# A graph kernel with two scatter-add layers: two tables of first sums, window loads and row stores shared out between ScalarE and SyncE

## The chip, the cores and the metric

One Trainium2 chip, one core. The time is the device time of one execution in microseconds; 3 runs of the kernel before have a median of 3468.78 us (3468.38 to 3479.09).

## The reference

Node features x (100000 x 64, fp32) and 50000 edges (src, dst, sorted by dst, with weights w).

```python
msg = relu([x[dst], x[src] - x[dst]] @ W_edge + b_edge)      # 50000 x 64
agg = segment_max(msg, dst)                                  # 0 where a node has no edge
h   = layernorm(x + agg + x @ W_res + b_res)                 # 100000 x 64
ax  = segment_sum(w * h[dst], src)
ax  = sigmoid(alpha) * segment_sum(w * ax[dst], src)
out = layernorm(h + clip(nan_to_num(ax - h), -10, 10))
```

A row of h differs from the plain linear layer only for nodes that have an edge (at most 50000), and the first segment sum is needed only at rows that occur as dst.

## The kernel before

The edges are padded to L = 50176 and worked through in NB = 98 batches of EB = 512 (G = 4 groups of P = 128). The nodes make 98 blocks of 1024, CH = 8 chunks of 128. Every engine has its own program over the batches, written out by hand (`over` unrolls RING = 4 batches), and they meet at semaphores; `after` and `hold` are waits. Buffers are rings of 4 or pairs.

Stage 1 (to about 1040 us) does messages. GpSimd gathers the rows x[src], x[dst] with eight indirect DMAs a batch (L474). TensorE transposes and multiplies (`turn`, `messages`), VectorE takes the running maximum, normalizes and stores finished rows of h to `hrow`; in the same batches TensorE and VectorE do the node layer (`nodes`, stored to `hd`) and look up, for each src, where it stands among the dst (`find`, L1124, gives `tot`). `places` (L852) writes for the edges two small 0/1 matrices of 25 and 33 columns a group; TensorE multiplies them to a histogram (`histogram`, L1133), which tells where the rows of each chunk of 128 nodes begin. VectorE's order in a batch is `roots` (L785, waits for ScalarE's deviation), `steps`, `places` (L856, L858), `finish` (L791, L795), `node`, `norm` with `counts` and the totals (L849), scan. ScalarE's order ends with `relu` (L551, waits for `find`) and `deviation` (L544). ScalarE also issues the DMAs that clear the tables.

Stage 2 (1065 to 1862 us, phase "a") does the first segment sum and packs. For each batch: `up` (L1189) brings rows of h, VectorE scans (L957) so that every edge has its dst row, `back` (L1203) turns, `weigh` multiplies by w, `compare` (L975) finds edges of one group of 128 with the same src, `merge` (L1215) adds them up by matmul so that rows within one add are unique, ScalarE copies the result (`sums_out`, L608), and GpSimd adds it to DRAM with four indirect accumulating DMAs (`add`, L481). Each group g has a table of its own, `axe[g]`, so each of the four adds waits only for the add of its own group one batch before. Beside it the kernel packs h: `spots` (L986) makes selection matrices, `pack` (L1227 to L1229) moves the rows that are the first of their dst together, `take_out` (L614) copies them, and `put` (L616) on ScalarE reads a row number (L619) and stores 256 rows to `packed` (L620), two stores a batch. The stores overlap in DRAM and must land in order, so each waits for the one before it.

Stage 3 (1900 to 3216 us, phase "b") does the second segment sum, and in the same batches spreads the packed rows over all nodes. `load_axe` on SyncE loads 128 KB from each of the four tables; `up` (L1193) adds the four by accumulating matmuls (16 of them, 32 instructions); then scan, compare (here over the whole batch), merge (10 matmuls, 20 instructions) and adds into one table `ax2`, where the adds of a batch wait for all of the last batch's (`b_sc`). For spreading, `load_windows` (L641) on ScalarE loads for each of 8 chunks of nodes a window of 128 packed rows that begins at a row read from `starts` (L644, L645); `windowed` (L995) makes selection matrices, `expand` (L1237, 8 matmuls) places the rows, `match` (L652) copies their marks, `replace` (L1006) blends them into the block of `hd` that SyncE loads and stores again. ScalarE's order in a batch b is `match` of b-2, `sums_out` of b-1, `load_windows` of b+3, and `load_windows(b+3)` waits for the expansion of b-1, whose ring slot it fills.

Stage 4 adds up, clips and normalizes, and writes the output.

## Time and profile before

| | |
|---|---|
| median of 3 runs | 3468.78 us |
| the profiled execution | 3499.77 us |
| its span | 3498.1 us |
| busy: PE, DVE, ACT, POOL | 82%, 59%, 24%, 61% |
| mean granted TensorE clock | 0.708 |
| DMA | 630650 packets, 557.89 MB, 159 GB/s |

PE is TensorE's matmuls, PEld its weight loads, DVE VectorE, ACT ScalarE, POOL GpSimd, SP SyncE; a q behind a name is the engine's queue, in which it waits or issues DMAs. An fp32 matmul stands in the trace as two instructions. A granted clock of 1.00 is 2.4 GHz, 0.50 is 1.2 GHz. A busy share averages over the stages, which have different limits, so the views have to be read stage by stage. A "chain" follows the work that ended last backwards, at each step to what released it.

### The profile page before, as it was taken

Reading aid. Unit: us, or ns where it says so; the run is one execution under the profiler, and the core shown is the slowest. Engines: PE = TensorE matmul, PEld = TensorE weight load, DVE = VectorE, ACT = ScalarE, POOL = GpSimd, SP = SyncE. Lnnn points to the kernel's source line nnn. Section 1 sums busy time; section 2 is a strip of 40 time slices with the busy share of each in tenths; the row PEclk is TensorE's granted clock in tenths of the full one; section 3 lists DMA queues with packets and bytes.
Section 4 is the critical chain, followed back from the end, with each engine's and each line's share of the span. In section 5 each row is a group of like instructions: output and inputs, shape, how many; then the busy total and the mean of one; then the engine's idle time right before and its main releaser. Section 6 shows DMA issues by size and latency. Waiting matters only on the chain.

```text
span 3498.1 us, 69479 instructions
## 1 busy us (share of the span) xinstructions
PE 2874.2 (82%) x15296; PEld 2423.8 (69%) x15296; DVE 2069.7 (59%) x8304; ACT 854.0 (24%) x2460; POOL 2123.1 (61%) x1674
## 2 busy tenths in 40 slices
PE   6777777777868888898985888888888888887998
PEld 5656555555547777787875887888878888786333
DVE  6777767777765554554552444545445444454998
ACT  3444444444440000000000000000000000000999
POOL 7777777777756777777774444444444444444443
PEclk8777777778665555555556777777777777777999
DMA  7777666766656677777775665665656556564997
GB/s 209 211 207 201 203 204 202 205 200 208 198 171 111 112 113 110 115 114 108 116 113 101 138 134 128 141 132 134 139 128 141 132 134 139 130 139 112 293 296 256
DMA packets 630650, 557.89 MB, mean 159 GB/s; under 512 B 377841, under 2 KB 454385, under 8 KB 630594
## 3 DMA queue, kind: packets, MB, share of 16 engines
q1 hardware_dynamic: 283266, 363.69, 37.8%
q0 software_dynamic: 137632, 51.35, 15.5%
q10 hardware_dynamic: 209696, 142.28, 13.8%
q8 instruction: 15, 0.25, 0.0%
q14 instruction: 41, 0.34, 0.0%
HBM read 350.65 MB, written 206.36 MB: 159 GB/s over the span
## 4 chain that ended last, share of the span: by engine, by line
ACTq 24%; POOL 22%; DMA 20%; PE 15%; issue 15%; DVE 3%; ACT 1%; SPq 0%; DVEq 0%; POOLq 0%
POOL early L474 21%; DMA packed<-early 18%; ACTq L644 11%; ACTq L645 9%; PE pQ L1237 4%; PE pX L1237 4%; ACTq L619 3%; DVE eb L1006 1%; PE pQ L1266 1%; PE pX L1268 1%; PE pX L1266 1%; PE pX L1269 1%; PE pQ L1268 1%; PE pQ L1269 1%; ACT em L652 1%
## 5 line engine op out<-in xcount | busy, mean ns | idle before, releaser
L481 POOL DMA_INDIRECT ax<-sums,addi_b x391 | 610.2, 1561 | 744.1 <-ACT sums L608 575.8
L474 POOL DMA_INDIRECT early<-in_x,gidx x782 | 777.2, 994 | 239.0 <-issue 237.4
L481 POOL DMA_INDIRECT axe<-sums,addi_a x391 | 608.8, 1557 | 234.7 <-issue 224.5
L1193 PE MATMUL pB<-ident,middle 128*64 128x128 f32 x3136 | 543.4, 355 | 16.2 <-DMA middle<-axe 16.2
L1193 PEld LDWEIGHTS pB<-ident,middle 128*64 128x64 f32 x3136 | 520.1, 190 | 27.5 <-issue 16.3
L1006 DVE COPY_PREDICATED eb<-em,pX 128x256 f32<-128x256 int32 x98 | 43.2, 440 | 645.4 <-ACT em L652 645.4
L652 ACT ACTIVATE em<-pX 128x4 f32<-128x4 f32 x98 | 17.0, 173 | 1236.1 <-issue 1226.5
L1237 PE MATMUL pX<-ew,et 128*128 128x65 f32 x784 | 140.1, 336 | 208.0 <-DVE eb L1006 208.0
L964 DVE TENSOR_TENSOR vals<-pX,wcol 128x256 f32<-128x256 f32 x196 | 81.6, 416 | 351.3 <-PE pX L1203 351.3
L1237 PEld LDWEIGHTS pX<-ew,et 128*128 128x128 f32 x784 | 126.5, 245 | 218.4 <-issue 218.2
L608 ACT ACTIVATE sums<-pD 128x256 f32<-128x256 f32 x196 | 75.2, 383 | 801.1 <-DMA axe<-sums,addi_a 471.9
L1113 PE MATMUL pD<-wnode,late 65*128 65x64 f32 x1568 | 243.6, 324 | 20.8 <-DMA late<-in_xt 20.8
L1113 PEld LDWEIGHTS pD<-wnode,late 65*128 65x128 f32 x1568 | 241.3, 243 | 22.4 <-issue 20.7
L1124 PE MATMUL pQ<-early 112*128 112x225 f16 x1568 | 245.1, 330 | 3.7
L957 DVE TENSOR_TENSOR_SCAN run<-keep,run,pB 64x512 f32<-64x512 f32 x194 | 245.3, 1264 | 1.2
L1215 PE MATMUL pD<-vals,early 128*128 128x64 f32 x1960 | 239.5, 278 | 0.8 <-DVE vals L964 0.8
L1215 PEld LDWEIGHTS pD<-vals,early 128*128 128x128 f32 x1960 | 226.2, 192 | 17.4 <-issue 17.4
L995 DVE TENSOR_SCALAR et<-upward,ew,origin 128x128 f32<-128x128 f32 x784 | 215.5, 376 | 7.9 <-issue 1.1
L1124 PEld LDWEIGHTS pQ<-early 112*128 112x128 f16 x1568 | 185.8, 123 | 40.6 <-issue 1.7
L502 POOL TENSOR_TENSOR late<-late 128x512 f32<-128x512 f32 x98 | 124.0, 1266 | 140.2 <-DMA late<-ax 92.9
L1227 PE MATMUL pQ<-early 128*128 128x65 f32 x392 | 126.1, 424 | 91.0 <-ACT early L614 90.6
L975 DVE SCALAR_TENSOR_TENSOR early<-srow,scolf,pQ 128x128 f32<-128x128 int32 (+3 forms) x392 | 200.5, 528 | 0.4 <-PE pD L1215 0.4
(170 smaller groups left out, 5279.3 us busy)
## 6 DMA issues: line engine op xcount, KB each, us to landing
srow<-in_src_row SPq DMA_DIRECT2D x294, 256.0 KB, 4.9
middle<-axe SPq DMA_DIRECT2D x392, 128.0 KB
axe<-zero ACTq DMA_DIRECT2D x96, 512.0 KB
ew<-packed ACTq DMA_DIRECT2D x784, 32.5 KB
late<-in_xt SPq DMA_DIRECT2D x98, 256.0 KB, 6.8
hd<-late SPq DMA_DIRECT2D x98, 256.0 KB
ax<-zero ACTq DMA_DIRECT2D x98, 256.0 KB
keep<-nf_row SPq DMA_DIRECT2D x196, 128.0 KB
```

Of the source, the lines that this page charges most:

```text
L474: nc.gpsimd.indirect_dma_start(rows[:, r, g % G, half_row:half_row + D], None, x, at(gidx[:, b * 2 * G + g:b * 2 * G + g + 1])).then_inc(p ...
L481: nc.gpsimd.indirect_dma_start(table_, at(addi[ph][:, col:col + 1]), sums[:, b % 2, g, :], None, compute_op=ALU.add).then_inc(into, 16)
L644: row = act.value_load(starts[0:1, ds(b * CH + c, 1)], min_val=0, max_val=L)
L645: act.dma_start(ew[:, r, c, :], packed[ds(row, P), :]).then_inc(e_win[r], 16)
L957: v.tensor_tensor_scan(run[0:D, q, :], keep[:, r, :], half(pB, q)[0:D, :], 0.0 if head else run[0:D, 1 - q, EB - 1:EB], ALU.mult, ALU.add) ...
L975: ins = v.scalar_tensor_tensor(out=into, in0=srow[:, r, lo:hi], scalar=scolf[:, ds(b * G + g, 1)], in1=pUpto[:, skipped + lo:skipped + hi] ...
L995: ins = v.tensor_scalar(et[:, q, c, :], upward[:, 0:P], ew[:, r, c, D:W], origin[:, ds(b * CH + c, 1)], ALU.subtract, ALU.is_equal)
L1113: ins = nc.tensor.matmul(half(pD, q)[:, c * D:(c + 1) * D], xn[:, r, c * P:(c + 1) * P], wnode[:, :], start=True, stop=True)
L1124: ins = nc.tensor.matmul(count_of(g), stepm[:, q, t, g * P:(g + 1) * P], blocks[:, t, part, 0:BLK + 1], start=(t == 0 and part == 0), stop ...
L1193: ins = nc.tensor.matmul(ordered[:, g, :], axl[:, r, t, g * D:(g + 1) * D], ident[:, :], start=(t == 0), stop=(t == G - 1))
L1215: ins = nc.tensor.matmul(half(pD, q)[:, i * D:(i + 1) * D], lhs, vals[:, q, j * D:(j + 1) * D], start=(j == i), stop=(j == js[-1]))
L1237: ins = nc.tensor.matmul(pOut[c // 4][:, c % 4, :], et[:, q, c, :], ew[:, r, c, :], start=True, stop=True)
```

## The change

Two tables of first sums (T = 2) instead of four. Groups 0 and 1 add into table 0, groups 2 and 3 into table 1. As both adds of a pair are in flight together, rows must be unique in the pair, so stage 2 compares and merges within pairs (6 matmuls instead of 4), and each pair waits for the same pair of the batch before. Stage 3 loads two tables and adds two (8 matmuls instead of 16). Stage 1 clears two tables less.

Stores to `packed` go from ScalarE to SyncE, which issues those of batch b-5 after the loads for batch b; both row numbers of a batch are read at once, ahead of the waits; the buffer `hs` gets four slots instead of two. SyncE waits for `c_base` before its first packing load. The window loads are divided: ScalarE reads four row numbers at once and loads chunks 0 to 3, for batch b+2 instead of b+3; SyncE loads chunks 4 to 7 of batch b after its other loads, with a wait for expansion b-4. `places` is eight tensor_scalar, each with a scalar from SBUF, instead of two tensor_tensor.

```diff
-        axe = [table(f"axe{g}", LT, D) for g in range(G)]
+        axe = [table(f"axe{t}", LT, D) for t in range(T)]
...
+            def put(b, r):
+                first_rows = rows_of(base, 2 * b, 2, L - 2 * P)
+                hold(c_evac, done(b))
+                for j in range(2):
+                    if not (isinstance(b, int) and b == 0 and j == 0):
+                        hold(c_put, 32 * b + 16 * j)
+                    sp.dma_start(packed[ds(first_rows[j], 2 * P), :].rearrange("(j p) w -> p j w", p=P),
+                                 hs[:, r, j, :].rearrange("p (j w) -> p j w", w=W)).then_inc(c_put, 16)
...
                 load_packing(b, r)
+                if not (isinstance(b, int) and b == RING):
+                    put(*last_of(b, r, k, RING + 1)[0:2])
...
             def load_axe(b, r):
-                for t in range(G):
+                for t in range(T):
...
+            def load_windows(b, r):
+                for c, row in enumerate(rows_of(starts, b * CH + HALF, CH - HALF, L)):
+                    sp.dma_start(ew[:, r, HALF + c, :], packed[ds(row, P), :]).then_inc(e_win[r], 16)
...
                 load_srow(b, r, bb["srow"])
+                hold(e_mm, done(b - RING))
+                load_windows(b, r)
                 store_block(b - RING, r)
...
                 for g in range(G if b < NB - 1 else G - 1):
-                    after(pool, a_sc[g], 16 * b)
-                    add("a", b, g, axe[g], a_sc[g])
+                    if g % T == 0:
+                        after(pool, a_sc[g // T], 32 * b)
+                    add("a", b, g, axe[g // T], a_sc[g // T])
...
-                        if inside(b + RING - 1) and later:
-                            load_windows(*next_of(b, r, k, RING - 1)[0:2])
+                        if inside(b + 2):
+                            load_windows(*next_of(b, r, k, 2)[0:2])
...
                 def load_windows(b, r):
                     after(act, e_mm, done(b - RING))
-                    for c in range(CH):
-                        row = act.value_load(starts[0:1, ds(b * CH + c, 1)], min_val=0, max_val=L)
+                    act.load(where, starts[0:1, ds(b * CH, HALF)])
+                    for c, reg in enumerate(where):
+                        row = act.snap(reg, min_val=0, max_val=L)
                         act.dma_start(ew[:, r, c, :], packed[ds(row, P), :]).then_inc(e_win[r], 16)
...
-                    for b in range(RING):
+                    act.wait_ge(c_put, 32 * NB + 16)
+                    for b in range(2):
                         load_windows(b, b)
...
-                v.tensor_tensor(place_hi[:, q, :, :], spread(hi[:, ds(b * G, G)], HI), counted, ALU.is_equal)
...
-                v.tensor_tensor(place_lo[:, q, :, :], spread(lo[:, ds(b * G, G)], LO + 1), counted, ALU.is_lt).then_inc(h_where, 1)
+                for g in range(G):
+                    v.tensor_scalar(place_hi[:, q, g, :], upward[:, 0:HI], hi[:, ds(b * G + g, 1)], None, ALU.is_equal)
+                    ins = v.tensor_scalar(place_lo[:, q, g, :], upward[:, 0:LO + 1], lo[:, ds(b * G + g, 1)], None, ALU.is_gt)
+                ins.then_inc(h_where, 1)
...
-                    lo, hi = (g * P if ph == "a" else 0), (g + 1) * P
+                    lo, hi = (g // T * T * P if ph == "a" else 0), (g + 1) * P
...
-                        js = (i,) if ph == "a" else range(i, G)
+                        js = range(i, (i // T + 1) * T) if ph == "a" else range(i, G)
```

`rows_of` on SyncE reads n row numbers with one load into n registers.

## Rows read from the trace of the kernel before

**Rows 1.** Stretches of stages 1 to 3: busy times, granted clock, DMA share, GB/s.

```profile
0.00:1040.00 1040.00, 776.36 (x4508) 600.84 (x4508) 740.99 (x2484) 476.18 (x1085) 780.05 (x794) 0.75 0.69 202
1065.00:1862.00 797.00, 695.25 (x3089) 629.42 (x3088) 400.58 (x1628) 64.60 (x195) 607.20 (x390) 0.50 0.73 112
1900.00:3216.00 1316.00, 1100.13 (x6860) 1056.16 (x6860) 635.14 (x2109) 54.51 (x294) 608.62 (x390) 0.75 0.60 133
```

**Rows 2.** Waits, 100 to 1000 us; gathers on the page and by source.

```profile
DVE inv L785 <- ACT dev L544: 224.3, 88, 3.4
...
ACT early L551 <- PE pQ L1124: 160.1, 85, 2.8
...
PE pQ L1133 <- DVE tot L849: 100.8, 67, 3.8
...
L474 POOL DMA_INDIRECT early<-in_x,gidx x782 | 777.2, 994 | 239.0 <-issue 237.4
...
L474 POOL DMA_INDIRECT early<-in_x,gidx x782: 940/944/1952, 2.8 to 1019.0; - x196
```

**Rows 3.** Timeline, VectorE and GpSimd, stages 1 and 2: start, us, instruction.

```profile
400.13 0.14 DVE L791 TENSOR_TENSOR factor<-inv,first 128x4 f32<-128x4 f32 x1
400.20 0.47 DVE L779 TENSOR_SCALAR early<-srow,key 112x512 f16<-112x512 int32 x1
400.27 1.94 POOL L474 DMA_INDIRECT early<-in_x,gidx  x1 [0.30 <-issue]
...
400.60 0.25 DVE L856 TENSOR_TENSOR place_hi<-hi,upward 128x100 f16<-128x100 f32 x1
...
400.98 0.41 DVE L795 TENSOR_TENSOR hring<-late,factor 128x256 f32<-128x256 f32 x1
...
1410.54 1.01 DVE L986 TENSOR_SCALAR early<-upward,slot 128x128 f32<-128x128 f32 x4
1411.46 1.26 DVE L957 TENSOR_TENSOR_SCAN run<-keep,run,pB 64x512 f32<-64x512 f32 x1
```

**Rows 4.** Stage 2: the chain by line, then TensorE's timeline from merge to merge.

```profile
by line: DMA packed<-early 81.3%; ACTq L619 12.2%; issue 4.9%; ACTq L620 1.8%; ACTq L37 0.0%
...
1410.53 1.97 PE L1215 MATMUL pD<-vals,late 128*128 128x64 f32 x8
...
1417.55 0.69 PE L1215 MATMUL pD<-vals,late 128*128 128x64 f32 x2
```

**Rows 5.** Stage 3: the chain by line, then ScalarE's issues and its next mask.

```profile
by line: ACTq L644 29.4%; ACTq L645 24.3%; issue 17.5%; PE pQ L1237 11.8%; PE pX L1237 10.4%; DVE eb L1006 3.9%; ACT em L652 1.8%; DVEq L1003 0.3%; ACTq L52 0.3%; DVEq L1002 0.2%; ACTq L37 0.2%; ACT sums L608 0.0%
...
2504.06 8.22 ACTq L645 DMA_DIRECT2D ew<-packed  x8
2512.39 0.17 ACT L652 ACTIVATE em<-pX 128x4 f32<-128x4 f32 x1 [12.81 <-issue]
```

**Rows 6.** The chain near the end of stage 3: start, us, what.

```profile
3192.10 1.55 POOL ax L481
...
3197.67 3.14 DMA ax<-sums,addi_b
...
3201.59 1.55 POOL ax L481
...
3207.16 4.71 DMA ax<-sums,addi_b
...
3212.65 1.55 POOL ax L481
```

**Rows 7.** TensorE's timeline at the start of stage 3, at full clock.

```profile
1887.67 3.71 PE L1193 MATMUL pB<-ident,middle 128*64 128x128 f32 x32
```

**Rows 8.** Timeline, last add of stage 2 to first of stage 3.

```profile
1862.01 1.55 POOL L481 DMA_INDIRECT axe<-sums,addi_a  x1 [0.30 <-issue]
...
1866.31 33.31 ACTq L645 DMA_DIRECT2D ew<-packed  x32
...
1900.81 1.55 POOL L481 DMA_INDIRECT ax<-sums,addi_b  x1 [37.25 <-ACT sums L608]
```

More of the change, by code:

```diff
@@ L204, in program @@
         again()
-        axl = carve(P, RING, G, G * D)
+        axl = carve(P, RING, T, G * D)
         hring = sb("hring", [P, RING, G * D])
-        carve, again = arena("late", 10000)
+        carve, again = arena("late", 10300)
         xn = carve(D + 1, RING, 2 * EB)
@@ L359, in _, with rows_of @@
             sp.wait_ge(p1_found, NB)
+            sp.wait_ge(c_base, 1)
             for b in range(RING):
                 load_packing(b, b)
+            where = [sp.alloc_register(f"sp_row{n}") for n in range(CH)]
+            def rows_of(table_, col, n, most):
+                sp.load(where[0:n], table_[0:1, ds(col, n)])
+                return [sp.snap(reg, min_val=0, max_val=most) for reg in where[0:n]]
+            def put(b, r):
[6 more added lines that the diff above has]
+                                 hs[:, r, j, :].rearrange("p (j w) -> p j w", w=W)).then_inc(c_put, 16)
             def feed_a(b, r, k):
@@ L380, in _ @@
             over(sp, NB, feed_a, peel=2)
+            for b in range(NB - RING - 1, NB):
+                put(b, b % RING)
+            last_row, = rows_of(base, NSUB - 1, 1, L - 2 * P)
+            sp.wait_ge(c_put, 32 * NB)
+            sp.dma_start(packed[ds(last_row + 2 * P, P), :], zero[:, 0:W]).then_inc(c_put, 16)
             def load_axe(b, r):
-                for t in range(G):
+                for t in range(T):
                     sp.dma_start(axl[:, r, t, :], axe[t][ds(b * EB, EB), :].rearrange("(p g) d -> p (g d)", g=G)).then_inc(bb["in"][r], 16)
+            def load_windows(b, r):
+                for c, row in enumerate(rows_of(starts, b * CH + HALF, CH - HALF, L)):
+                    sp.dma_start(ew[:, r, HALF + c, :], packed[ds(row, P), :]).then_inc(e_win[r], 16)
             def load_block(b, r):
@@ L401, in _ @@
                 load_srow(b, b, bb["srow"])
-            for g in range(G):
-                sp.wait_ge(a_sc[g], 16 * (NB if g < G - 1 else NB - 1))
+            for t in range(T):
+                sp.wait_ge(a_sc[t], 32 * NB - 16 * t)
+            load_axe(0, 0)
+            load_axe(1, 1)
+            sp.wait_ge(u_moved, 32)
+            sp.wait_ge(c_put, 32 * NB + 16)
             for b in range(RING):
-                load_axe(b, b)
+                if b > 1:
+                    load_axe(b, b)
+                load_windows(b, b)
             def feed_b(b, r, k):
@@ L517, in zeros @@
                 act.dma_start(block_of(ax2, b), zero[:, 0:CH * D]).then_inc(tables_zeroed, 16)
-                if not (isinstance(b, int) and b >= NB // RING * RING):
+                if r < T and not (isinstance(b, int) and b >= NB // RING * RING):
                     clear(axe_rows[r], ds(k * 16, 16), 16)
@@ L603, in sums_out @@
                         if ph == "a":
-                            for g in range(G):
-                                act.wait_ge(a_sc[g], 16 * (b - 1))
+                            for t in range(T):
+                                act.wait_ge(a_sc[t], 32 * (b - 1))
                         else:
@@ L612, in take_out @@
                     act.wait_ge(c_mm, done(b))
[L613 to L621 removed]
+                    after(act, c_put, 32 * (b - RING + 1))
+                    nc.scalar.activation(hs[:, r, :, :].rearrange("p j w -> p (j w)"), pPack, ACT.Copy).then_inc(c_evac, 1)
                 def second_pass(b, r, k):
@@ L626, in second_pass @@
                     if ph == "a":
-                        if not (isinstance(b, int) and b < 2):
-                            put(older[0], older[1], 1)
                         if later:
@@ L631, in second_pass @@
                             take_out(*old[0:2])
-                            put(old[0], old[1], 0)
                     else:
@@ L663, in _ @@
                 if ph == "a":
-                    put(end - 1, (end - 1) % RING, 1)
                     sums_out(end, end % RING, 0)
                     take_out(end, end % RING)
-                    put(end, end % RING, 0)
-                    put(end, end % RING, 1)
-                    act.wait_ge(c_put, 32 * NB)
-                    row = act.value_load(base[0:1, NSUB - 1:NSUB], min_val=0, max_val=L - 2 * P)
-                    act.dma_start(packed[ds(row + 2 * P, P), :], zero[:, 0:W]).then_inc(c_put, 16)
-                    act.wait_ge(c_put, 32 * NB + 16)
                 else:
@@ L1191, in up @@
                         else:
-                            for t in range(G):
+                            for t in range(T):
                                 ins = nc.tensor.matmul(ordered[:, g, :], axl[:, r, t, g * D:(g + 1) * D], ident[:, :],
-                                                       start=(t == 0), stop=(t == G - 1))
+                                                       start=(t == 0), stop=(t == T - 1))
                     ins.then_inc(s["up"], 1)
```

41 lines of the change are left out of this document (17 added, 24 removed).

## The prediction

> **What bounds the kernel now.** I read first the stretches of the four stages, then, stage by stage, the waits, the chain of waits and the timeline. The profiled execution takes 3499.8 us (span 3498.1); the median of the runs shown is 3468.8, 31.0 us less. I make the sum against 3499.8 and take 31 off at the end.
>
> The reader should see three long stages and a short one in [rows 1]: messages to 1040, the first sums from 1065 to 1862, the second sums from 1900 to 3216, then a last pass of some 280 us, which the change does not touch. Each stage runs over 98 batches, so a period is 797/98 = 8.13 in the second, 1316/97 = 13.57 in the third (97 from first add to first add); in the first it is 900/88 = 10.2 us, by the 88 waits counted in [rows 2] between 100 and 1000 us, and about 10.3 over the whole.
>
> Stage 1 is a ring with a second bound beside it. In [rows 2] VectorE waits in each batch for ScalarE's deviation, ScalarE waits for TensorE's find, and TensorE needs VectorE's totals before it; so each microsecond put on VectorE between reciprocal and totals is in the ring, and its `places` (L852) stand there. GpSimd's gathers wait for nothing (0.3 us of issue before each), so they run as fast as they can: 782 in 1016 us (2.8 to 1019.0) are 10.4 us a batch [rows 2]. The two are nearly equal.
>
> The first sums hang on the stores to `packed`: 81.3% of the chain is their landing [rows 4]. In the 740 us of this chain (1100 to 1840) stand some 182 stores, two in 8.13 us, so each lands in 0.813 x 740/182 = 3.3 us, and two of them one after the other with a row read and an issue in between make the 8.13.
>
> The second sums hang on ScalarE's queue: its lines L644 and L645, the reading of one row number and the issue of one window, are 54% of the chain, the expansion by TensorE 22% [rows 5]. Eight issues take 8.22 us, 1.03 each, and the mask follows directly. By the code they wait for the expansion of batch b-1, the mask waits for them, the blend for the mask and the next expansion for the blend: a closed ring.
>
> **The change, part by part.**
>
> Windows and row numbers, stage 3. ScalarE now issues four, after one read of four numbers, and for batch b+2 instead of b+3, so that what they wait for (expansion b-2) is what its own mask has already waited for. The ring is open: 8.2 us of issue become at most 4.1, and lie beside the expansion. SyncE gets four (at most 4.1 us) behind its loads; with two loads of sums less, its batch is below 9 us even at 1.03 for each of nine or ten issues. What is late next? GpSimd: its adds of a batch wait until the last batch's adds have all landed, since there is one table `ax2`. The trace shows this bound by itself at the end of the stage, where ScalarE has no more loads: first adds at 3192.10, 3201.59 and 3212.65, periods of 9.49 and 11.06 [rows 6]. These are the ends. I take 10.6, above their mean of 10.3, since at the end of the stage fewer loads are in flight than in the middle. 97 x 10.6 = 1028 against 1316: -288.
>
> Two tables instead of four, on TensorE in stage 3. L1193 goes from 32 to 16 instructions a batch, leaving 16 + 20 (merge) + 4 (back) + 16 (expansion) = 56. At the full clock 32 of them take 3.71 us [rows 7], 0.116 each, so 6.5 us in all; at half clock the 32 of a period of stage 2 take 7.02 us [rows 4], 0.22 each at most, so some 12.0 us with their small gaps. The granted clock of the stage is 0.75 [rows 1] and changes within each batch. With at least a third of them at full speed TensorE stays below 10.6; I count it as hidden, and the all-slow case is a rival. If it hid nothing at all, the price is that case's 1.4 us a batch.
>
> Two tables, stage 2. The merge of a pair takes six matmuls in place of four: 12 instructions instead of 8. The clock is 0.50 throughout [rows 1]. From merge to merge TensorE needs 7.02 us when nothing holds it (1410.53 to 1417.55, [rows 4]); four more at 0.22 make 7.9. Two comparisons become twice as wide; VectorE is busy for half of this stage (400.6 of 797 us, [rows 1]) and has room. GpSimd's four adds are unchanged, 1.86 apart, 7.4 us, and wait for a pair of a batch ago instead of a single one: the second of the pair was issued three adds (5.6 us) before, against landings of adds of 3.14 and 4.71 us [rows 6]. So nothing, or little.
>
> The ordered stores by SyncE. They stay one after the other: two landings of 3.3 us, two issues, and per batch one read of two numbers, ahead of the wait. Queued behind these waits are the four loads of the next batch, and they are issued while the second store is in flight. Lower end: 6.6 + 0.4 = 7.0. Upper end: loads of 1.03 each outlast the landing by 0.8, a read of 1.0 and two issues come on top, 9.2. A value in the middle, 7.8, is just below TensorE's 7.9, so TensorE becomes the bound; with some jitter I take 8.0. (8.0 - 8.13) x 98 = -13. Ends: 7.4 (GpSimd) gives -72, 9.2 gives +105.
>
> Between stages 2 and 3. From the last add (1862.01) to the first (1900.81) it is 38.8 us, of which ScalarE's first 32 windows take 33.3 [rows 8]. Now eight are on ScalarE, at most 8.3 us, so 13.8 is the lower end; but SyncE issues its last stores, then blocks, keep and row loads, then the sums, all in one queue. I take 24: -15. Ends -25 and 0.
>
> `places`, stage 1. Two tensor_tensor become eight tensor_scalar with a scalar from SBUF. The two take 0.38 us together (400.60 to 400.98). The new ones are 25 and 33 wide. The nearest row of their kind is L986, four in 0.92 us with a mean width of 192 (1410.54 to 1411.46), 0.23 each; the narrowest operation of any kind, L791, makes room for the next after 0.07 [rows 3]. So 0.56 to 1.84 us for eight, that is +0.18 to +1.46. L986 is the nearest in kind and L791 in width, so I take the middle, 0.15 each, 1.2, +0.8. A little is absorbed where VectorE waited a moment for ScalarE's copy, and where gathers came late: +0.55 net. 97 x 0.55 = +53. Ends: +10 and +130. The clears of two tables less free some DMA time; nobody waits for it here.
>
> One row speaks for a gain there. A gather takes 0.94 us, but 1.94 at 400.27, where L856, L858 and L795 run beside it [rows 3], and all gathers together take 777.2 us, 39 more than 782 of the median's 0.944 [rows 2]. The Trainium skill, page "SBUF — State Buffer", section "SBUF: two separate sides", has a rule for it: a VectorE operation with two SBUF inputs, or in a two-port mode, holds a port pair that it shares with GpSimd, and the other is blocked until it ends. By that rule the eight tensor_scalar, which have one SBUF input each, would free GpSimd. By the sum it is worth nothing, because the ring is the later of the two once it has grown; by the rule it would be up to 39 us less in this stage. That is rival A.
>
> **Sum.** 53 - 13 - 15 - 288 = -263. 3499.8 - 263 = 3236.8; less the 31: 3206, rounded 3208.
>
> **The rivals.**
> A, stage 1 follows GpSimd: it is the gathers that pace it, the small operations cost what L791 does, and the gathers lose their delays. A batch is then 8 x 1.244 = 9.95 us against 10.29, 97 x -0.34 = -33 instead of +53: 3122. Against it: [rows 2] show the ring closed in all batches. Chance 0.12.
> B, TensorE at half clock all through stage 3, since it has half of its long stretch of first matmuls left: 12.0 a batch. For it: stage 2 never leaves 0.50. Against it: the mean of stage 3 is 0.75, with the same merges and expansions as after the change. 97 x 12.0 = 1164, -152: 3344. Chance 0.10.
> C, slower: SyncE's queue in stage 2. Each load of sums, keep and rows stands behind two landings, and each store behind the four loads of a batch in its own queue (640 KB by their shapes). If a store needs more than its present 3.3 us, the period is two of these plus some 2.4. The other terms give -250, so it decides from 8.13 + 250/98 = 10.7 us a batch, stores of 4.1 us at the upper end of the issue costs (9.2 + 2 x 0.75) and longer ones below it; with 6.5 us each it is 15.4, +712 in that stage, 3930. Against it: the loads have a lead of more than a batch. Chance 0.03.
> That the change does not open the ring of stage 3 (reading four numbers costs as much as four reads) alters nothing: 4.1 us stay hidden.
>
> **How the numbers follow.** Forecast 0.75, A 0.12, B 0.10, C 0.03. The forecast's own range: stage 3 from 9.49 to 11.06 a batch is -107 to +45 around the point, stage 1 -43 to +77, stage 2 -59 to +118 (its far ends unlikely), the passage -10 to +15; taken together and not all at one end, 3090 to 3300. With A inside and half of B out, 3090 to 3315 holds 8 in 10. Faster by over 0.3% (10 us, about what a measurement of this kernel tells from no change): 0.96; within 0.01; slower 0.03.
>
> **What would show it.** Right: in stage 3 adds start 9.5 to 11 us apart and wait for `ax` DMAs, not for ScalarE's sums; L652 waits for TensorE; the 33 us before the first add are gone; in stage 2 TensorE is busy almost without gaps at 0.50 and `packed` has left the chain; in stage 1 gathers are all near 0.94 us, GpSimd waits for TensorE's transposes and the reciprocals are 10.8 us apart. Wrong: a first add of stage 3 that follows ScalarE's sums by 0.7 us; periods of 12 with a clock of 0.50; stores that still lead the chain of stage 2; a first stage of 1010 us.

## The result, and the profile after

The changed kernel takes 3323.69 us (median, 3323.09 to 3328.58), the kernel before 3473.94 us beside it: ratio 0.957, 95% interval 0.954 to 0.960. The forecast was 3208 us, the range ended at 3315. The direction was right and the time lies outside the range. The profiled execution of after takes 3323.1 us, its span is 3321.4 us; before had a span of 3498.1.

The adds divide both profiles alike. In the two kernels, by the first and last start of each group of adds:

| | before | after | difference | forecast |
|---|---|---|---|---|
| stage 1, to the first add | 1065.0 | 1146.8 | +81.8 | +53 |
| stage 2, first to last add | 797.0 | 766.1 | -30.9 | -13 |
| passage | 38.8 | 34.2 | -4.6 | -15 |
| stage 3, first to last add | 1315.6 | 1095.1 | -220.5 | -288 |
| last pass | 281.7 | 279.2 | -2.5 | 0 |
| profile to median | | | 0 | -31 |

After, the gathers and the adds by source, in the first two columns of numbers least/median/greatest ns, then first and last start:

```profile
L512 POOL DMA_INDIRECT early<-in_x,gidx x782: 939/947/1159, 2.8 to 1068.4; - x196
...
L519 POOL DMA_INDIRECT axe<-sums,addi_a x391: 1557/1560/1631, 1146.8 to 1912.9; - x196
L519 POOL DMA_INDIRECT ax<-sums,addi_b x391: 1556/1562/1616, 1947.1 to 3042.2; - x196
```

The stretches of after that answer to [rows 1] (PE, PEld, DVE, ACT, POOL, granted clock, DMA share, GB/s):

```profile
0.00:1068.00 1068.00, 817.06 (x4352) 657.92 (x4352) 779.16 (x2929) 456.75 (x1036) 748.77 (x793) 0.67 0.60 167
1147.00:1913.00 766.00, 760.65 (x3477) 706.23 (x3476) 436.04 (x1628) 75.22 (x195) 608.31 (x391) 0.50 0.67 114
1947.00:3042.00 1095.00, 921.60 (x5412) 868.95 (x5411) 634.12 (x2114) 61.37 (x293) 608.52 (x390) 0.72 0.63 137
```

**Stage 1.** The gathers had no gaps before [rows 2]; now GpSimd waits. The waits of after between 100 and 1000 us (us in total, times, longest):

```profile
POOL early L512 <- issue: 187.2, 613, 0.4
...
POOL early L512 <- PE pX L1131: 86.5, 45, 3.5
```

VectorE's timeline of one batch, to be read beside [rows 3]:

```profile
400.10 0.23 DVE L810 RECIPROCAL inv<-dev 128x12 f32<-128x12 f32 x1 [2.85 <-ACT dev L583]
...
401.11 0.22 DVE L881 TENSOR_SCALAR place_hi<-upward,hi 128x25 f16<-128x25 f32 x1
401.25 0.23 DVE L882 TENSOR_SCALAR place_lo<-upward,lo 128x33 f16<-128x33 f32 x1
...
402.11 0.23 DVE L882 TENSOR_SCALAR place_lo<-upward,lo 128x33 f16<-128x33 f32 x1
402.25 0.41 DVE L820 TENSOR_TENSOR hring<-late,factor 128x256 f32<-128x256 f32 x1
...
405.95 0.15 DVE L874 TENSOR_TENSOR tot<-count,pQ 128x4 f32 x1
...
411.55 0.23 DVE L810 RECIPROCAL inv<-dev 128x12 f32<-128x12 f32 x1 [3.31 <-ACT dev L583]
```

The reader should see the eight start 0.14 us apart, 1.14 us together, in front of the totals for which TensorE waits, and the next reciprocal 11.45 us after the last.

**Stages 2 and 3.** The chain by line in stage 2 (1150 to 1910 us), then in stage 3 (1950 to 3040 us):

```profile
by line: PE pD L1241 35.1%; PE pB L1215 23.4%; PE pQ L1253 10.9%; PE pQ L1255 10.9%; PE pQ L1254 10.9%; PE pX L1229 8.5%; issue 0.2%; DVE vals L989 0.1%; ACT early L656 0.1%; SPq L285 0.0%
...
by line: DMA ax<-sums,addi_b 42.4%; POOL ax L519 41.6%; issue 12.7%; ACT sums L650 3.4%; POOLq L39 0.0%; ACTq L649 0.0%
```

In stage 2 TensorE is the whole chain, and `packed` has left it [rows 4]. In stage 3 ScalarE's reads and issues, 54% in [rows 5], have left it; what is left is the adds and the landing of the last of each batch. One such wait in the timeline:

```profile
2506.11 1.56 POOL L519 DMA_INDIRECT ax<-sums,addi_b  x1 [0.30 <-issue]
2506.11 0.36 SPq L421 DMA_DIRECT2D hd<-eb  x1
2506.68 0.33 SPq L417 DMA_DIRECT2D eb<-hd  x1
2507.29 0.81 SPq L410 DMA_DIRECT2D middle<-axe  x2
2507.97 1.57 POOL L519 DMA_INDIRECT ax<-sums,addi_b  x1 [0.30 <-issue]
2508.34 0.52 SPq L312 DMA_DIRECT2D keep<-nf_row  x1
2509.04 0.44 SPq L309 DMA_DIRECT2D srow<-in_src_row  x1
2510.44 1.89 SPq L414 DMA_DIRECT2D ew<-packed  x4
2513.41 0.38 ACT L650 ACTIVATE sums<-pD 128x256 f32<-128x256 f32 x1 [8.56 <-DMA ax<-sums,addi_b]
...
2514.17 1.56 POOL L519 DMA_INDIRECT ax<-sums,addi_b  x1 [4.63 <-ACT sums L650]
```

The batch's fourth add starts at 2507.97 and the next batch's first at 2514.17. The chain gives the landing 5.42 us; [rows 6] had 3.14 and 4.71. The bracket puts the wait down to ScalarE's copy, but that copy is the next batch's and waits for the same landing: by the code the adds of batch b and the copy of batch b+1 wait for the same count of landings. GpSimd goes on 0.78 us after a landing, with or without it. From the fourth add to the next first add less this 0.78, the landing is 4.91 us in the median of 80 batches of after. All landings of stage 3 below are worked out like this. SyncE, beside it, sends two first sums (256 KB), a keep row (128 KB), row numbers (256 KB) and four windows (133 KB).

### The profile page after: what moved, and what is told of

It is laid out like the page before. It is cut to its first block, busy times and chain, and to the rows that moved or that the text cites. A ratio compares the mean times of both kernels' runs of the same rounds, so it can differ in the third digit from the quotient of the medians.

```text
span 3321.4 us, 64860 instructions
## 1 busy us (share of the span) xinstructions
PE 2820.7 (85%) x14120; PEld 2382.9 (72%) x14120; DVE 2175.9 (66%) x8892; ACT 871.2 (26%) x2460; POOL 2094.2 (63%) x1674
## 4 chain that ended last, share of the span: by engine, by line
PE 41%; DVE 16%; DMA 15%; POOL 14%; issue 9%; ACT 5%; DVEq 1%; ACTq 0%; SPq 0%; POOLq 0%
DMA ax<-sums,addi_b 14%; POOL ax L519 14%; PE pD L1241 8%; PE pQ L1150 8%; PE pB L1215 5%; DVE early L852 3%; ACT early L590 3%; PE pQ L1253 3%; PE pQ L1255 3%; PE pQ L1254 3%; PE pX L1229 2%; DVE late L826 2%; DVE place_lo L882 1%; DVE place_hi L881 1%; PE pQ L1292 1%
## 5 line engine op out<-in xcount | busy, mean ns | idle before, releaser
L512 POOL DMA_INDIRECT early<-in_x,gidx x782 | 746.9, 955 | 318.5 <-issue 223.0
L1219 PE MATMUL pB<-ident,middle 128*64 128x128 f32 x1568 | 324.7, 394 | 20.7 <-DMA middle<-axe 20.7
L1219 PEld LDWEIGHTS pB<-ident,middle 128*64 128x64 f32 x1568 | 293.8, 210 | 31.1 <-issue 20.9
L1139 PE MATMUL pD<-wnode,late 65*128 65x64 f32 x1568 | 296.0, 370 | 20.1 <-DMA late<-in_xt 19.7
L1139 PEld LDWEIGHTS pD<-wnode,late 65*128 65x128 f32 x1568 | 295.4, 289 | 23.2 <-issue 20.3
L1241 PEld LDWEIGHTS pD<-vals,early 128*128 128x128 f32 x1960 | 250.9, 209 | 53.3 <-issue 53.3
L1241 PEld LDWEIGHTS pD<-vals,late 128*128 128x128 f32 x1176 | 258.3, 329 | 36.3 <-issue 36.3
L1241 PE MATMUL pD<-vals,late 128*128 128x64 f32 x1176 | 276.6, 426 | 4.2 <-DVE vals L989 4.2
L1150 PE MATMUL pQ<-early 112*128 112x225 f16 x1568 | 273.2, 356 | 4.4
L989 DVE TENSOR_TENSOR vals<-pX,wcol 128x256 f32<-128x256 f32 x196 | 81.8, 417 | 236.3 <-PE pX L1229 236.3
L1150 PEld LDWEIGHTS pQ<-early 112*128 112x128 f16 x1568 | 198.9, 131 | 50.9 <-issue 2.3
L1159 PE MATMUL pQ<-place_lo,place_hi 128*25 128x33 f16 x392 | 26.1, 186 | 246.2 <-DVE tot L874 244.9
```

What stands on the lines that cost most here:

```text
L512: nc.gpsimd.indirect_dma_start(rows[:, r, g % G, half_row:half_row + D], None, x, at(gidx[:, b * 2 * G + g:b * 2 * G + g + 1])).then_inc(p ...
L1139: ins = nc.tensor.matmul(half(pD, q)[:, c * D:(c + 1) * D], xn[:, r, c * P:(c + 1) * P], wnode[:, :], start=True, stop=True)
L1150: ins = nc.tensor.matmul(count_of(g), stepm[:, q, t, g * P:(g + 1) * P], blocks[:, t, part, 0:BLK + 1], start=(t == 0 and part == 0), stop ...
L1219: ins = nc.tensor.matmul(ordered[:, g, :], axl[:, r, t, g * D:(g + 1) * D], ident[:, :], start=(t == 0), stop=(t == T - 1))
L1241: ins = nc.tensor.matmul(half(pD, q)[:, i * D:(i + 1) * D], lhs, vals[:, q, j * D:(j + 1) * D], start=(j == i), stop=(j == js[-1]))
```

## The experiments

Twelve edits and one repetition. Stage lengths are read from the adds as in the table; chips differ (the kernel before took 3469 to 3506 us beside these runs, by medians), so each is compared with the changed kernel by stages, and its ratio is to the kernel before on its own chip.

**The changed kernel again (e0).**


> The changed kernel itself once more, as the base for the runs beside it on the same chip. Both theories: its stages as before, 1146 to 1150 us to the first add, second stage 766 us, third stage 1090 to 1116 us, the whole 3320 to 3345 us.


3341.6 us, ratio 0.956; stages 1148.1, 766.0, 34.9, 1109.0, 282.1. In e1, e2 and e4 below, which leave stage 3 alone and ran on another chip, it takes 1112 to 1115 us. So stage 3 moves by up to 20 us from chip to chip, stage 2 not at all.

Four chips stand behind the edits: e1 to e4 ran on one, e0, e5, e6 and e9 on a second, e7, e8 and e10 on a third, e11 and e12 on a fourth. Lengths of stage 3 that differ by less than 20 us are told apart only within one of these groups.

### Stage 1: the small operations and the ring

**Old places (e1).**
```diff
-   for g in range(G):
-       v.tensor_scalar(place_hi[...], upward[...], hi[...], None, ALU.is_equal)
-       ins = v.tensor_scalar(place_lo[...], upward[...], lo[...], None, ALU.is_gt)
+   v.tensor_tensor(place_hi[...], spread(hi[...], HI), counted, ALU.is_equal)
+   v.tensor_tensor(place_lo[...], spread(lo[...], LO + 1), counted, ALU.is_lt)
```


> The changed kernel with one part undone: VectorE builds the place rows of a batch with two tensor_tensor again instead of eight tensor_scalar. Theory: the first stage grew by 81.8 us (1065.0 to 1146.8 us until the first add of the first sums) because the eight take 0.7 us more than the two between reciprocal and totals, and that stands in the ring of VectorE, ScalarE and TensorE; the two tables and the fewer clears have no part in it. Then the first add comes at 1060 to 1075 us and the whole takes 3240 to 3255 us. Rival: most of the 82 us comes from something else of the change (transfers, the lower granted clock as a cause of its own); then the first add stays above 1110 us and the whole above 3285 us. The long gathers of 1.5 to 1.9 us must come back in both, and should cost nothing by the theory.

**Places a batch ahead (e2).** The call of `places` moves from behind `steps` to the end of VectorE's batch, for batch b+1.


> The changed kernel with the eight tensor_scalar moved to the end of VectorE's work of a batch and made for the batch after, so that they lie outside the stretch from reciprocal to totals. Theory: the ring loses their 1.2 us, so a period of 11.1 us falls until GpSimd's gathers bound it, 8 x 0.95 to 0.97 plus their gaps, 9.7 to 10.2 us; the first add comes at 1010 to 1050 us, the whole takes 3190 to 3230 us. Then this form would also be faster than the old one of two tensor_tensor, since the gathers are not blocked. Rival: VectorE is bound by its whole work of a batch, or the ring closes elsewhere (ScalarE and TensorE alone need the 10.3 us of before); then the first add stays at 1065 us or above and the whole at 3240 us or above.

**The kernel before with the new places alone (e5).**


> The kernel before with only the eight tensor_scalar in place of the two tensor_tensor. In the kernel before GpSimd's gathers had no gaps (0.3 us of issue each, 782 in 1016 us) and so set the pace of the first stage at 10.3 to 10.4 us a batch, with the ring of VectorE, ScalarE and TensorE just below it. Theory: with the eight the ring is the longer, 11.0 to 11.1 us, gaps appear in the gathers, and the first add comes 70 to 85 us later than the 1065 us of before; stages two to four are unchanged (797, 1316, 282 us), so the whole is 65 to 85 us above the kernel before. Rival: the lengthening needs something else of the change with it; then less than 30 us above before.

The gathers and first adds by source, of e1:
```profile
L512 POOL DMA_INDIRECT early<-in_x,gidx x782: 940/944/1957, 2.9 to 1028.3; - x196
L519 POOL DMA_INDIRECT axe<-sums,addi_a x391: 1555/1559/1677, 1075.4 to 1841.4; - x196
```
of e2:
```profile
L512 POOL DMA_INDIRECT early<-in_x,gidx x782: 940/944/1201, 2.8 to 1001.3; - x196
L519 POOL DMA_INDIRECT axe<-sums,addi_a x391: 1555/1559/1630, 1062.0 to 1828.0; - x196
```
and of e5:
```profile
L474 POOL DMA_INDIRECT early<-in_x,gidx x782: 938/944/1281, 2.9 to 1063.3; - x196
L481 POOL DMA_INDIRECT axe<-sums,addi_a x391: 1552/1553/1718, 1141.6 to 1878.8; - x196
```
e1: 3273.7 us (ratio 0.934), first add at 1075.4, 71 us earlier; e2: 3258.4 (0.929), 1062.0, 85 us earlier; e5: first add 76.6 us later than before. The form and place of these small operations is nearly the whole of stage 1's loss; 10 us are left in e1, and e6 below, whose first stage is that of the kernel before, has its first add 6 us later too (1071.1). Both wholes lie above the expectation, e1 by 19 us and e2 by 28: some 17 us of each are a longer third stage, as in e0, and e2's first stage is 12 us above the theory's window, with the last gather at 1001.3 but the first add only 60.7 us later. Two readings of the gathers follow. Without the eight in the ring (before, e1, e2) the gathers run without gaps and set the pace, and the first add comes 46 to 61 us behind the last gather; with them in the ring it comes 78 to 82 us behind: the ring has become the later. And the gathers of 1.9 us come and go with the tensor_tensor: GpSimd is busy with gathers for 785.8 us in e1 and 759.5 in e2, and of the 27 us between their last gathers 13 reach the first add. The port rule of the prediction (the Trainium skill, "SBUF — State Buffer", section "SBUF: two separate sides") fits this trace: the greatest gather takes 1952 to 1957 ns in the runs with the old places, 1159 to 1347 ns in those with the new. Its gain was there to be had, but only once the eight were outside the ring.

e5 as a whole is 3519.1 us, ratio 1.007 (1.005 to 1.010), 22 us above before where 65 to 85 were expected. The rival, that the eight need something else of the change, does not hold either, since the first stage grew in full. It is the second stage that gave back: it took 737.2 us in place of 797.0, with the same instructions.

**The kernel before with places ahead (e12).**


> The kernel before with the eight tensor_scalar in place of two tensor_tensor, made a batch ahead, so outside the ring. First stage, by the theory (GpSimd's gathers set its pace before, and long gathers beside tensor_tensor are gone): gathers without gaps at 10.2 us a batch, first add at 1055 to 1065 us against 1065 to 1075 us with the old places. Second stage, whose instructions are unchanged and which took 797 us in two profiles with the old places and 737 us with the eight in the ring: if the slower first stage (ring behind the gathers) is what set that, it is 790 to 800 us here; if the form of the places is, 735 to 745 us. The third stage stays at 1316 us. The whole is 10 us below to 5 us above the kernel before in the one case, 55 to 75 us below in the other.


3445.4 us, ratio 0.985 (0.982 to 0.987), 53 us below before. First add at 1061.9, as expected. Stage 2: 747.4 us, nearest to the second case (735 to 745) and just outside it, as is the whole. A slow first stage is therefore not needed for a short second one; it went with the form of the places three times (797 in before and e6; 737 and 747 in e5 and e12). The trace shows only the difference: from one store to `packed` to the next it takes 4.08 us in the mean of before, 3.77 in e5 and 3.82 in e12, and the pause of GpSimd between two batches is 0.73, 0.11 and 0.23 us longer in the mean than that between two adds of a batch. How VectorE's instructions of the stage before bring that about stays open. The changed kernel does not depend on it: 766 us in every run that leaves its second stage alone, bound by TensorE.

### Stage 2: TensorE at half clock

**Wide merges (e4).** Twelve merge matmuls move 128 columns instead of 64; the second 64 are not used. The edit of the merge itself, for stage 2; beside it `vals` gets 64 columns of zeros at its end, and ScalarE copies only the used halves:
```diff
-   matmul(half(pD, q)[:, i * D:(i + 1) * D], lhs, vals[:, q, j * D:(j + 1) * D])
+   matmul(half(pD, q)[:, 2 * i * D:2 * (i + 1) * D], lhs, vals[:, q, j * D:(j + 2) * D])
```


> The changed kernel with the twelve merge matmuls of the second stage 128 columns wide in place of 64 (the second half of the columns is not used; the first sums are the same). Theory: the second stage runs at 7.9 us a batch because TensorE stays at half its clock there (granted 0.51) and has 32 back to back plus 12 more instructions a batch; with more columns moved the granted clock rises, TensorE leaves the chain, and GpSimd's four adds of 1.86 us or SyncE's two stores bound the stage at 7.45 to 7.7 us, 20 to 45 us less, the whole 3278 to 3305 us. Rival: the clock stays at 0.50 and the wider matmuls cost what they cost in columns; the stage stays at 766 us or grows to 800 us, the whole 3320 to 3360 us.


Stage 2 took 741.1 us, 25 less. From first add to first add it is 7.60 us a batch in the mean, of which the four adds and their issues are 7.44, and between 1200 and 1850 us GpSimd is 39.9% of the chain, the largest part. The stretch 1200 to 1850 us of e4:
```profile
1200.00:1850.00 650.00, 509.65 (x3052) 463.69 (x3051) 381.40 (x1442) 57.06 (x172) 533.72 (x343) 0.78 0.77 119
```
against 650.00 us busy at 0.50 in after. More columns, less time: TensorE left its lower level of 1.2 GHz for over half of the stage. The whole was 3325.7 us (ratio 0.949, 0.947 to 0.950), against 0.956 for the changed kernel on other chips. That is 21 us above the expectation, which had not allowed for the third stage of this chip, 1115.0 us.

### Stage 3: reads, division, and the landing

**Reads of four in the kernel before (e6).**
```diff
-   for c in range(CH):
-       row = act.value_load(starts[0:1, ds(b * CH + c, 1)], min_val=0, max_val=L)
+   for part in range(0, CH, 4):
+       act.load(where, starts[0:1, ds(b * CH + part, 4)])
+       for c, reg in enumerate(where):
```


> The kernel before with one part of the change only: ScalarE reads the row numbers of its eight windows four at once in the third stage; the windows stay on ScalarE, in the same order, and four tables stay. Theory: the stage of 1316 us was bound by eight reads and issues of 1.03 us each inside a closed ring; with about 0.5 us each (as SyncE's four in 1.9 us after the change) the ring shortens by 4 us to some 9.5 us a batch, below what GpSimd's adds need, so they bound it as in the changed kernel: 10.6 to 11.6 us a batch, the third stage 1040 to 1130 us, the whole 180 to 270 us below before. The division between two queues and the two tables are then worth little in this stage. Rival: it is the division that opens the ring; then reading four at once alone leaves the stage above 1180 us.


3195.6 us, ratio 0.913 (0.910 to 0.916): this one part, alone, is faster than the whole change. Stage 3 took 1022.2 us, 293 less than before, the passage 25.1. That is outside what I had expected, on the good side: 1040 to 1130 us of stage, and a whole 180 to 270 us below before, where it is 301. ScalarE's eight issues, with the second read among them, take 4.28 us in the timeline (from 2505.27) in place of 8.22 [rows 5]. The chain of stage 3 (2000 to 2900 us) of e6:
```profile
by line: POOL ax L481 44.3%; DMA ax<-sums,addi_b 38.4%; issue 13.7%; ACT sums L610 3.7%; ACTq L609 0.0%
```

**All windows on ScalarE in the changed kernel (e7).**


> The changed kernel with one part undone: all eight windows of a batch are on ScalarE again, as two reads of four numbers, still for batch b+2, and SyncE issues none. ScalarE issues its windows just after a landing (the copy of the sums ahead of them waits for it), so no window is in flight with the last add; SyncE's blocks, first sums, keep row and row numbers still are. Theory (it is SyncE's four windows and what follows them that lengthen the last add's landing): landing 3.3 to 3.9 us, period 9.7 to 10.5 us, third stage 945 to 1020 us against 1109 us of the changed kernel on its last chip, the whole 3185 to 3265 us; the half of the change that divides the windows then costs time. Rival (any load there lengthens it): landing stays at 4.5 to 5.5 us, third stage above 1070 us. Second rival: eight issues of 4.4 us on ScalarE close the ring with the mask again; the chain then shows ScalarE's window issues.


3248.3 us, ratio 0.935; stage 3 1023.0 us, landing 4.04 us. With two tables as with four the stage is 1022 to 1023 us when ScalarE issues all windows; e6 and e7 ran on two chips, so a gain or loss of up to 20 us by the two tables stays open. The division costs some 70 us: 1091.6 in e10 on the same chip, which differs from the changed kernel only in windows and blocks, and 1095.1 in after, against 1023.0. The stage came out 3 us above the theory's window, the landing 0.14.

The theory's reason, windows in flight beside the add, is not what e7 changed most. SyncE's other loads moved too. In the median the keep row leaves SyncE 0.12 us and the row numbers 0.83 us after the start of the fourth add in after, and 2.70 and 3.41 us after it in e7. The runs that follow separate the two.

**Late loads (e3).** SyncE waits before its loads of stage 3:
```diff
+   hold(b_sc, 64 * (b - RING - 1))
    load_axe(b, r)
```


> The changed kernel with one more wait for SyncE in the third stage: its loads for batch b begin only when the adds of batch b-6 have landed, where now they are issued with the last add of that batch or just before. Theory (contention): the landing of the last add takes 4.6 to 5.5 us instead of the 3.1 to 4.7 us of before because about 1 MB of loads is in flight with it; moved away, it lands in 3.2 to 4.2 us, the period falls from 11.3 to 9.7 to 10.5 us, and the whole to 3200 to 3265 us. Rival 1: an indirect add to the one table lands in about 5 us at four tiles in the queue whatever else is in flight; then the period stays at 11.2 to 11.5 us and the whole at 3305 to 3340 us. Rival 2: the loads then fall on the next batch's adds or come too late for TensorE, and the period grows; the whole is above 3340 us and the chain of stage 3 shows loads or TensorE.


3206.9 us, ratio 0.915; stage 3 980.2 us, landing 3.57 us. Contention is shown: the same adds land 1.3 us sooner than in after, and the stage is 132 to 135 us shorter than in e1, e2 and e4 on the same chip.

**The wait one, two and three steps later (e9, e11, e10).** It stands ahead of the keep row, of the row numbers, of the windows.


> As the run with late loads (3206.85 us, third stage 980 us, last add landed in 3.5 us), but the new wait stands one step later in SyncE's queue: the two loads of first sums (256 KB a batch by their shapes) are issued at once as in the changed kernel, and only keep row, row numbers, windows and blocks wait for the landing of the adds. If the two loads of first sums alone disturb the last add, its landing stays at 4.6 to 5.5 us and the stage at 1080 to 1115 us. If it is what comes behind them, the landing is 3.5 to 3.8 us and the stage 975 to 1000 us. If it is the bytes in flight whatever their kind, it lies between, 4.0 to 4.6 us and 1010 to 1070 us.

> The wait for the landing stands between SyncE's keep row (128 KB by its shape) and its row numbers (256 KB): first sums and keep row are issued at once as in the changed kernel, row numbers, windows and blocks wait. With both at once the third stage took 1091.6 us and the last add landed in 4.75 us, with both late 962.6 us. If it is the row numbers (more bytes, 128 copies of one row) that lengthen the landing, it is 3.3 to 3.8 us and the stage 955 to 1000 us. If it is the keep row, 4.5 us or more and above 1060 us. If both share it by their bytes, 3.8 to 4.4 us and 1000 to 1050 us.

> As the runs with late loads, but the wait stands directly ahead of SyncE's four windows: first sums, keep row and row numbers (some 640 KB a batch by their shapes) are issued at once as in the changed kernel, only windows and blocks wait for the landing of the adds. If windows and blocks are what lengthens the last add's landing, it is 3.3 to 3.8 us, and the third stage takes 950 to 1000 us. If it is keep row and row numbers, the landing stays at 4.5 us or above and the stage above 1060 us. If it is all bytes alike, it lies between: above the 963 us of the run in which only the first sums go ahead, 1000 to 1060 us.

| issued with the last add | landing | stage 3 | whole, ratio |
|---|---|---|---|
| nothing (e3) | 3.57 | 980.2 | 3206.9, 0.915 |
| first sums (e9) | 3.35 | 962.6 | 3196.5, 0.915 |
| and keep row (e11) | 3.75 | 998.4 | 3225.0, 0.922 |
| and row numbers (e10) | 4.88 | 1091.6 | 3314.0, 0.955 |
| and windows, blocks (after) | 4.91 | 1095.1 | 3323.7, 0.957 |

SyncE and GpSimd in e9's timeline:
```profile
2500.17 0.81 SPq L410 DMA_DIRECT2D middle<-axe  x2
2500.72 1.56 POOL L521 DMA_INDIRECT ax<-sums,addi_b  x1 [0.30 <-issue]
2504.60 0.53 SPq L312 DMA_DIRECT2D keep<-nf_row  x1
...
2505.09 1.56 POOL L521 DMA_INDIRECT ax<-sums,addi_b  x1 [2.81 <-ACT sums L652]
```
and in e10's:
```profile
2507.13 1.57 POOL L521 DMA_INDIRECT ax<-sums,addi_b  x1 [0.30 <-issue]
2507.50 0.52 SPq L312 DMA_DIRECT2D keep<-nf_row  x1
2508.20 0.44 SPq L309 DMA_DIRECT2D srow<-in_src_row  x1
...
2512.66 1.55 POOL L521 DMA_INDIRECT ax<-sums,addi_b  x1 [3.96 <-ACT sums L652]
```
The fourth add is followed by the next first one after 4.37 us in e9 and 5.53 us in e10. The landing in e9 is even below what I had set for it (3.5), and its stage is 146 us shorter than e0's on the same chip. First sums issued just ahead of the add do no harm, the windows behind it none either; the keep row costs 0.4 us, the row numbers 1.1 us more. For e11 I had set bounds for "by bytes" (1000 to 1050 us) and for "row numbers" (955 to 1000): it came out at 998.4. By bytes the row numbers' share would be two thirds; it is 93 of 129 us. As these three runs are from three chips, that does not rule out a share by bytes.

The packets in the traces show where the time goes. An add moves 256 packets of 256 B in two bursts, the second from about 2 us after its start. Keep row and row numbers are 64 and 128 packets of 2 KB, and such a packet takes 84 ns in the median, where one of the add and one of the first sums (1 KB) take 46 and one of a window (260 B) 19. Medians of 80 batches:

| | packets of 2 KB from 1.75 to 4.5 us after the add's start | end of the add's last packet |
|---|---|---|
| e9 | 0 | 2.98 |
| e11 | 64 | 3.30 |
| e10 | 191 | 4.45 |
| after | 190 | 4.41 |

An estimate from the same packets: 64 of them at a mean of 0.103 us, over 16 DMA engines, are 0.41 us, and 191 at 0.107 are 1.28 us, against 0.40 and 1.53 us of landing. The windows' packets start only from 3.0 us on, when most of the add's are through. What the table does not separate is size and moment: the first sums move in packets of 1 KB, and most of them (1.2 to 2.4 us in e9) are through before the second burst is. No run issues them where the row numbers stand. The Trainium skill, "DMA: Bandwidth & Descriptors", section "Queues, rings and completion order", says that each DMA engine takes turns between the queues that have work, a whole packet at a time. By that rule an add waits behind other queues' packets, and for longer the bigger these are. The traces agree for the packets of 2 KB; whether one of 1 KB at the same moment would cost less, no run shows.

### All together

**e8** has the places ahead, the wait of e9, the wide merges, and the first load of first sums ahead of keep rows and row numbers in the passage.


> The changed kernel with four edits that act in different stages: places made a batch ahead (outside the ring), keep row, row numbers, windows and blocks of stage 3 behind the landing of the adds, merges of the second stage 128 columns wide, and the first load of first sums issued ahead of the eight keep and row number loads between stages 2 and 3. If they add up: first stage 1062 us, second 741 us, passage 22 to 30 us against 33 to 35 us, third 963 us, last 281 us, the whole 3065 to 3085 us, 8% below the changed kernel. Rival: they disturb each other (another phase of the loads at the start of a stage, as the second stage was 737 us in place of 797 us where only the first stage had been altered); then one stage is off by more than 20 us, the whole above 3100 us.


```profile
L515 POOL DMA_INDIRECT early<-in_x,gidx x782: 940/944/1199, 2.8 to 998.0; - x196
L522 POOL DMA_INDIRECT axe<-sums,addi_a x391: 1555/1560/1726, 1062.8 to 1799.3; - x196
L522 POOL DMA_INDIRECT ax<-sums,addi_b x391: 1555/1561/1649, 1828.2 to 2781.7; - x196
```
3057.0 us, ratio 0.880 (0.878 to 0.883): 1062.8, 736.5, 28.9, 953.5, 279.4. The edits add up, each stage within 1 us of its part alone or up to 9 us better, so that the whole is 8 us below what I had expected; the 9 us are in stage 3, whose part alone ran on another chip. It beats both kernels, by 12% and, with 0.956 for the changed one, by 8%. All three long stages now follow GpSimd: gathers, adds, adds and landings.

## Why the prediction was wrong, point by point

The error is 3323.7 - 3208 = 116 us. By its own terms: stage 3 gives +67, the 31 us between profile and median +31, stage 1 +29, the passage +10, stage 2 -18, the last pass -2, together 117.

- **Stage 3, the term that was mis-sized (67 us).** The step "These are the ends. I take 10.6, above their mean of 10.3, since at the end of the stage fewer loads are in flight than in the middle" had the mechanism: GpSimd's adds wait for a landing, as the chain shows. But the period is 11.25 us from first add to first add (11.29 as the prediction counts, 1095.1/97), above the upper end of 11.06. The rows at the end of the stage measured a landing with few loads, and I took the end of the stage for a bound of the middle. What is missing is what SyncE issues just behind the last add, keep row and row numbers: 1.5 us of landing, and 146 us of stage (962.6 in e9 against 1109.0 in e0 on the same chip). I had counted SyncE's queue as hidden since its engine has time; its bytes are not. Moving four windows there also moved the moment of its loads (e7 against after). Measured on one chip the miss is larger than 67: e5, whose third stage is that of the kernel before, and e0 ran side by side and took 1316.9 and 1109.0 us there, 208 less where 288 were forecast.
- **The 31 us.** The profile before was 3499.8 us against runs of 3468 to 3485, and I took the difference off the forecast as if it were the same for both kernels. After, profile and median agree within 1 us. The spans of the two profiles differ by 176.7 us and the medians side by side by 150, so some 27 us of the differences in the table are not the change. The kernel before takes 3469 to 3506 us by chip, so the likely source is the chip; on the chip of e0, e5 and e6 the medians are 155 apart. There, from stages 1 and 2 of e6 and passage, stage 3 and last pass of e5, which are as in the kernel before, to those of e0 it is +77, -31, -4, -208 and +1, together -165. In which stage the rest lies no run shows.
- **Stage 1 (29 us).** The price of "0.15 each, 1.2" is right: they start 0.14 apart. Between 100 and 1000 us the period of the reciprocals grew from 10.28 to 11.14 us in the mean, 0.86, and 97 of these are 83. Of it 0.64 lie between reciprocal and totals (5.27 to 5.91), and 0.21 between totals and the next reciprocal (5.02 to 5.23). So two steps failed. The +0.55 left after what "is absorbed" was too low by 0.1. And nothing was put down for the other part of the ring: the granted clock of the stage is 0.67 where it was 0.75, and TensorE's find (L1150), which is in that part, takes 2.79 us in the mean where it took 2.49. The clock is 0.74 in e1 and 0.82 in e2, whose periods are 10.40 and 10.24; whether the longer period lowered it or something else did is not shown.
- **"[Rows 2] show the ring closed in all batches"** was used against rival A. It says who waits in the ring, not who paces the stage: gathers without gaps did that before, and e2 is the state that rival A describes, when the ring has been shortened and not lengthened.
- **Stage 2 (-18 us).** TensorE became the bound, at 7.86 us a batch in the mean from first add to first add where its sum gave 7.9; the jitter to 8.0 is not there, with TensorE busy for 760.7 of 766 us. The rest: 97 periods lie between first and last add, and the term had 98. SyncE's stores landed in 2.3 us (median of after), not the 3.3 on which its 7.8 stood. Behind TensorE stand GpSimd's adds: with TensorE out of the way in e4 a batch takes 7.60 us.
- **The passage (10 us).** 34.2 us. The chain of after between the stages:
```profile
1921.98 0.39 SPq L410
1922.42 7.66 DMA middle<-axe
...
1947.15 1.56 POOL ax L519
```
The first sums are issued behind four blocks, four keep rows and four row numbers, as foreseen, but land in 7.66 us behind their bytes; in e8, where they went ahead, a landing in this chain took 2.21 us and the passage 28.9.
- **Rivals.** B did not occur: the clock of stage 3 is 0.72. C did not: stores have left the chain. Reading four numbers costs less than thought: four issues take 1.89 us on SyncE in after, and eight with a read among them 4.28 us in e6, where the prediction allowed 4.1 for four.

## What to carry to other kernels

When a wait is removed and the next one is a landing, price that landing with the transfers that will be issued beside it, not from a quiet stretch; and when issues move to another queue, write down at which moment of the batch its bytes now leave. Ask of every stage which engine has no gaps, since a chain of waits inside a ring shows who waits, not who paces. A part of a change can be worth more than the whole: here the reads alone gave a ratio of 0.913, the whole 0.957. And stage lengths of two profiles from different chips can differ by more than the effect in question (here 20 us in stage 3), so put a run of the base kernel beside each group of edits.

## What was not expected of the hardware

- A load issued up to 1.1 us after an indirect add still delays its landing: it goes from 3.35 to 4.88 us with keep row and row numbers (packets of 2 KB), while 256 KB of first sums (packets of 1 KB) issued some 0.5 us ahead of it cost nothing.
- Twelve matmuls of 128 columns in place of 64 raised the granted clock of a stage from 0.50 to 0.78 and took 140 us off TensorE's busy time in 650 (e4).
- Stage 2 of the kernel before lasts 797 or 737 to 747 us with the same instructions, by the form of two small operations of the stage before it. Its cause is open.
